# A four-layer kernel of attentions and feed-forward nets: one pipeline for the last net, values projected once, a lag of two steps, roots by pair on GpSimd

## The diff under test

In `mha` the context is loaded once and one values product takes a whole tile of 128 tokens, so there are four per group and one wait in place of eight and two; ScalarE's copies pick the sequences apart. The loads at the start are spread over two queues, with the keys' first. The last layer's attention also makes the ternary weights and the parts of the bias, an operation per step on VectorE and GpSimd. The second layer's attention is rewritten: its gathers read their offsets directly (`Fetched`, as `mha` has it), keys and values of four groups come first, and a group is finished in the step after the one that normalises it. In the mLSTM GpSimd makes the inverse roots of a pair of tiles by a power, VectorE adds the rows, the output's PSUM bank alternates by pair, the second half of the gates is chained during the first tiles, and the experts are loaded in six parts between keys. The last net is one pipeline from the statistics to the output; its tokens lie with a blank place at both ends of a sequence, and each tap's product takes one sequence of 64 tokens from there, so the shifted copies are gone.

```diff
 def mha(kit, tag, experts=None, ahead=None, ternary=None):
...
-        cT = [sb(f"cT{i}", [C, NB, 2, S]) for i in range(2)]
+        cT = [sb(f"cT{i}", [C, GROUP]) for i in range(2)]
...
+        weights = TernaryWeights(kit, *ternary, sb, sem) if ternary else None
...
-                for b in range(4):
-                    ins = nc.tensor.matmul(p_j[:, b * C:(b + 1) * C], cT[g % 2][:, half * 4 + b], W["Wv"][:, :], start=True, stop=True)
+                for t in range(GT):
+                    ins = nc.tensor.matmul(p_j[:, t * C:(t + 1) * C], cT[g % 2][:, t * P:(t + 1) * P], W["Wv"][:, :], start=True, stop=True)
...
+                if weights and 0 <= n - WEIGH_AT < weights.STEPS:
+                    weights.ternarise(v, n - WEIGH_AT)
...
 def attention(kit, tag, experts, ahead):
...
-        results = Results(kit, experts, sb, sem)
+        results = Fetched(kit, experts, sb, sem)
...
+            for g in range(EARLY):
+                keys(g)
+                values(g)
+            pe.wait_ge(rest_in, 16 * 4)
+            for n in range(NG + 1):
+                if live(n):
+                    turn_rows(n)
                 if live(n - 1):
...
+                    turn_weights(n - 1)
                 if live(n):
...
+                    queries(n)
                 if live(n - 1):
...
+                    attend(n - 1)
+                if live(n):
+                    scores(n)
+                if live(n - 1):
+                    output_bias(n - 1)
+                    output(n - 1)
+                if live(n) and EARLY + n < NG:
+                    keys(EARLY + n)
+                    values(EARLY + n)
...
 def mlstm(kit, tag, experts, ahead):
...
-            store(1)
-            load_experts(kit, sp, ahead)
             for g in range(2, NG):
                 keys(g)
                 forgets(g)
+                if g == 2:
+                    store(1)
+                load_experts(kit, sp, ahead, g - 2, PARTS)
...
+                pool.wait_ge(root_ready, k + 1)
+                nc.gpsimd.tensor_tensor(hr[:, k % RING], hv[:, k % RING], half_powers[:, :], ALU.pow).then_inc(scaled, 1)
...
+def last_layer(kit, attn, ffn, experts, out):
+
     with ExitStack() as st:
...
+        sb, _, _ = scoped(kit.nc, st, ffn)
+        q = Quantised(sb)
+        mha(kit, attn, experts, ternary=(ffn, q))
+        quantised_ffn(kit, ffn, q, out)
...
-                    nc.tensor.matmul(p_h[s][:, :], bias_rows[:, :], bias_parts[:, :], start=True, stop=False)
-                    for k in range(TAPS):
-                        ins = nc.tensor.matmul(p_h[s][:, :], xs[s][:, k, :], w1t[:, k, :], start=False, stop=(k == TAPS - 1))
...
+                nc.tensor.matmul(p_h[s][:, :], q.bias_rows[:, :], q.bias_parts[:, :], start=True, stop=False, skip_group_check=True)
+                for k in range(TAPS):
+                    for i in range(2):
+                        ins = nc.tensor.matmul(p_h[s][i * S:(i + 1) * S, :], xT[j // GT % 2][:, b + i, k:k + S], q.w1t[:, k, :], start=False, stop=(k == TAPS - 1),
+                                               skip_group_check=True)
...
+            for n in STEPS:
+                if n == STEPS[0]:
+                    spread(0)
...
+                if tile_of(n - 2):
+                    add(n - 2)
+                if tile_of(n + 1):
+                    quantise(n + 1)
+                for lead, work in ((10, spread), (9, center), (8, token_scale), (7, round_tokens)):
+                    g = group_at(n, lead)
+                    if g is not None and (g, lead) != (0, 10):
+                        work(g)
```

More of the change, by code:

```diff
@@ L251, in _ @@
             context(0)
[L252 to L256, removed]
+            sp.dma_start(W["Wk"][:, :], A[f"{tag}_Wk"]).then_inc(k_in, 16)
+            sp.dma_start(bias["bk"][:, :], column("bk")).then_inc(k_in, 16)
             context(1)
-            if inputs:
-                inputs.load_x(sp, range(1, NG))
             for g in range(NG):
                 keys(g)
+                if inputs and g == 0:
+                    inputs.load_x(sp, range(1, NG))
                 if g + 2 < NG:
@@ L304, in _ @@
                     inputs.lay_out(pool)
+                if weights and 0 <= n - WEIGH_AT < weights.SPLIT:
+                    weights.split_bias(pool, n - WEIGH_AT)
         @block.scalar
@@ L457, in _ @@
                     inverse_sums(n - 1)
+                if weights and n == WEIGH_AT + weights.SUMMED:
+                    weights.mean(v, p_o)
                 if tile(n + 1):
@@ L490, in weigh @@
                 if t == 0:
-                    pe.wait_ge(v_ready, 2 * g + 2)
+                    pe.wait_ge(v_ready, g + 1)
                 if j >= 1:
                     pe.wait_ge(o_ready, j)
+                if weights and j + 1 == WEIGH_AT + weights.SUMMED:
+                    weights.total(pe, p_o)
                 for h in range(2):
@@ L1109, in _ @@
             run(pe, -2, -2, D, step)
[L1112 to L1156, removed]
 def attention(kit, tag, experts, ahead):
@@ L1186, in attention @@
+        (s_ps, mx_ready, d_ready, e_ready, sums, p_ready, t_ps, pT_ready, a_ps, a_ready, y_ps, y_added) = (
+            sem(n) for n in "s_ps mx_ready d_ready e_ready sums p_ready t_ps pT_ready a_ps a_ready y_ps y_added".split())
         X = kit.X
-        results = Results(kit, experts, sb, sem)
+        results = Fetched(kit, experts, sb, sem)
         block = st.enter_context(nc.Block())
-        group, tiles = lambda n: bass.ds(n * GROUP, GROUP), lambda n: bass.ds(n * GT, GT)
-        def run(engine, step):
-            pipelined(engine, (-2, NG + 2), NG, step, 2, NG - 4)
+        live = lambda g: 0 <= g < NG
@@ L1210, in _ @@
-            run(sp, step)
+            sp.dma_start(bo[0:1, :], A[f"{tag}_bo"].rearrange("(a c) -> a c", a=1)).then_inc(bo_in, 16)
+            for g in range(2, EARLY):
+                context(g)
+            for n in range(PARTS):
+                if EARLY + n < NG:
+                    context(EARLY + n)
+                sp.wait_ge(qT_ready, n + 1)
+                load_experts(kit, sp, ahead, n, PARTS)
         @block.gpsimd
         def _(pool):
-            for g in range(2):
-                results.fetch(pool, g, g, lambda i, k: i >= k)
@@ L1391, in _, with keys, values @@
-            run(pe, step)
+            def keys(g):
+                pe.wait_ge(ctx_in[g % 2], 16 * (g // 2 + 1))
+                if g >= 1:
+                    pe.wait_ge(kT_ready, g)
+                nc.tensor.matmul(p_k[:, :], w["Wk"][:, :], cT[g % 2][:, :], start=True, stop=True).then_inc(k_ps, 1)
+            def values(g):
+                if g >= 1:
+                    pe.wait_ge(v_ready, g)
+                for j in range(PAIRS):
+                    for e in range(2):
+                        r, b, at = j % 2, 2 * j + e, (j // 2 * 2 + e) * C
+                        ins = nc.tensor.matmul(p_v[r * S:(r + 1) * S, at:at + C], cT[g % 2][:, b * S:(b + 1) * S], w["Wv"][:, :], start=True, stop=True)
+                ins.then_inc(v_ps, 1)
@@ new lines, in turn_rows, with queries @@
+            def turn_rows(g):
+                pe.wait_ge(xn_ready, g + 1)
+                if g >= 1:
+                    pe.wait_ge(qT_ready, g)
+                for j in range(GT):
+                    ins = nc.tensor.transpose(p_x[:, j * P:(j + 1) * P], xn[:, j, :], kit.ident[:, :])
+                ins.then_inc(xT_ps, 1)
+            def queries(g):
+                pe.wait_ge(xnT_ready, g + 1)
+                nc.tensor.matmul(p_x[:, :], w["Wq"][:, :], xnT[g % 2][:, :], start=True, stop=True).then_inc(q_ps, 1)
@@ new lines, in scores @@
+            def scores(g):
+                pe.wait_ge(qT_ready, g + 1)
+                pe.wait_ge(kT_ready, g + 1)
+                if g >= 1:
+                    pe.wait_ge(d_ready, g)
+                for b in range(NB):
+                    e, j = b % 2, b // 2
+                    ins = nc.tensor.matmul(p_s[e * S:(e + 1) * S, j * S:(j + 1) * S], QT[:, b * S:(b + 1) * S],
+                                           KT[:, g * GROUP + b * S:g * GROUP + (b + 1) * S], start=True, stop=True)
+                ins.then_inc(s_ps, 1)
@@ L1409, in mlstm @@
     NP = TILES // 2
-    RING = 8
-    BATCHES = ((0, 4), (4, 8), (8, 12), (12, 14), (14, NP))
-    ENDS = [last for _, last in BATCHES]
+    RING, PARTS = 8, NG - 2
     with ExitStack() as st:
@@ L1613, in _ @@
                 if g == 3:
-                    chain(0)
-            chain(1)
-            for n in range(-1, TILES + 4):
+                    forget_gates(0)
+                    soft_exponential(0)
+                    soft_logarithm(0)
+                    least(0)
+            forget_gates(1)
+            for n in range(-1, TILES + 5):
                 if n + 1 < TILES:
                     decays(n + 1)
+                if n == 0:
+                    soft_exponential(1)
+                if n == 7:
+                    least(1)
```

(97 more changed lines are left out.)

949 lines of the change are left out of this document (450 added, 499 removed).

## What the kernel has to compute

```python
x = x + L0_xattn(layernorm(x), ctx)   # 16 heads of 8 channels: q Wq, k Wk, v Wv, softmax, Wo
x = x + L0_ffn(layernorm(x))          # 8 experts 128 -> 512 -> 128, top 2 by softmax
x = x + L1_xattn(layernorm(x), ctx)   # one head of 128 channels, (q_in + attended) Wo
x = x + L1_ffn(layernorm(x))          # 16 experts with a capacity, top 2
x = x + L2_xattn(layernorm(x), ctx)   # mLSTM: 8 heads, D = exp(log_D - max), C = qk * D,
                                      # h = C v / max(|sum C|, exp(-max)); layernorm of h per head, * out_w
x = x + L2_ffn(layernorm(x))          # 8 experts and a fallback
x = x + L3_xattn(layernorm(x), ctx)   # as L0
x = x + L3_ffn(layernorm(x))          # the lines below
...
def bit_linear(x, w): return act_quant(x) @ weight_quant(w).T   # 8-bit tokens, ternary weights
h = bit_linear(x, w1)                 # 128 -> 512
h = silu(depthwise_conv1d(h, conv_w, conv_b))   # 3 taps along the sequence
return bit_linear(h, w2)              # 512 -> 128
```

## The kernel as it stood

| what | value |
|---|---|
| time, median of 3 | 1583.66 us |
| profiled execution: its time, its span | 1585.6 us, 1583.8 us |
| mean granted TensorE clock | 0.844 |
| busy in the span: TensorE, VectorE, ScalarE, GpSimd | 1194.6, 936.6, 722.0, 566.7 us |
| first layer: attention, experts (first instruction of GpSimd in the next stage) | to 199.6, to 405.7 us |
| second layer: attention, experts | to 527.8, to 760.1 us |
| third layer: mLSTM, experts | to 990.9, to 1214.5 us |
| last layer: attention, tokens and weights, products | to 1415.1, to 1471.1, to 1583.8 us |

### Its profile

The page is one execution under the profiler, slowest core; times in us unless marked ns, Lnnn a source line. Parts: engine busy times, 40 slices in busy tenths (PEclk is TensorE's granted clock), DMA queues, the critical chain, the costliest instruction groups (busy, mean ns, idle before and its releaser), DMA issues. The chain is left out here.

```text
span 1583.8 us, 33683 instructions
## 1 busy us (share of the span) xinstructions
PE 1194.6 (75%) x10495; PEld 937.5 (59%) x10499; DVE 936.6 (59%) x2901; ACT 722.0 (46%) x1400; POOL 566.7 (36%) x694
## 2 busy tenths in 40 slices
PE   4999856999279738999245884549997799942898
PEld 2666555999246628999123553539996466621454
DVE  2655456666376585666654454565665777648555
ACT  2555442666144405665144453405663455523355
POOL 2122113444572105443663033105443655113221
PEclk9999956999689658999677887559998799975899
DMA  4332011222245102223563410102223333110000
GB/s 111 74 93 69 8 54 28 70 70 64 74 139 202 56 1 58 69 69 63 124 122 73 162 30 3 54 1 68 68 70 87 79 68 68 14 43 0 11 20 23
DMA packets 151280, 101.26 MB, mean 64 GB/s; under 512 B 77569, under 2 KB 138370, under 8 KB 150722
## 3 DMA queue, kind: packets, MB, share of 16 engines
q1 hardware_dynamic: 135842, 63.10, 15.8%
q0 software_dynamic: 13312, 27.29, 7.5%
q10 hardware_dynamic: 2016, 9.47, 1.7%
HBM read 72.27 MB, written 23.86 MB: 61 GB/s over the span
## 5 line engine op out<-in xcount | busy, mean ns | idle before, releaser
L1032 POOL DMA_INDIRECT L_ffn_e_xin<-normed_rows,L_ffn_row_token x224 | 211.7, 945 | 362.4 <-PE L_ffn_e_p_x L1100 187.4
L1094 PE MATMUL L_ffn_e_p_h<-L_ffn_e_xT,L_ffn_e_w 128*128 128x128 f32 x1792 | 242.3, 280 | 0.0
L1069 DVE TENSOR_TENSOR L_ffn_e_hT<-L_ffn_e_p_h,L_ffn_w_b 128x512 f32<-128x512 f32 x224 | 155.0, 692 | 143.3 <-PE L_ffn_e_p_h L1094 142.9
L1106 PE MATMUL L_ffn_e_p_y<-L_ffn_w_w,L_ffn_e_hT 128*128 x1792 | 236.2, 275 | 0.0
L1094 PEld LDWEIGHTS L_ffn_e_p_h<-L_ffn_e_xT,L_ffn_e_w 128*128 128x128 f32 x1792 | 224.0, 196 | 0.0
L1106 PEld LDWEIGHTS L_ffn_e_p_y<-L_ffn_w_w,L_ffn_e_hT 128*128 128x128 f32 x1792 | 217.5, 192 | 0.1
L1056 ACT ACTIVATE L_ffn_e_hT<-L_ffn_e_hT 128x512 f32<-128x512 f32 x224 | 141.2, 631 | 164.1 <-DVE L_ffn_e_hT L1069 159.9
L1052 ACT ACTIVATE L_ffn_e_w<-L_ffn_w_w 128x512 f32 x224 | 137.4, 617 | 117.1 <-PEq L86 107.8
L1154 POOL DMA_INDIRECT L_xattn_rows<-expert_rows,L_xattn_where x128 | 125.8, 983 | 79.7 <-DVE L_xattn_where L1125 43.4
L395 DVE TENSOR_REDUCE L_xattn_mx<-L_xattn_p_s 128x16 f32<-128x1024 f32 x64 | 78.4, 1224 | 117.4 <-PE L_xattn_p_s L484 117.1
L2165 PE MATMUL L_ffn_m_p_h<-L_ffn_w1t,L_ffn_m_xs 128*128 128x512 f32 x192 | 89.4, 602 | 9.8 <-POOL L_ffn_m_xs L2095 9.7
(11 more groups left out here) (319 smaller groups left out, 2169.9 us busy)
## 6 DMA issues: line engine op xcount, KB each, us to landing
expert_rows<-L_ffn_e_y SPq DMA_DIRECT2D x224, 64.0 KB, 1.5
L_xattn_cT<-in_ctxT_dram SPq DMA_DIRECT2D x48, 256.0 KB, 3.5
normed_rows<-L_ffn_r_xn SPq DMA_DIRECT2D x24, 256.0 KB
L_ffn_w_w<-in_L_ffn_w_dram ACTq DMA_DIRECT2D x8, 768.0 KB, 5.1
L_ffn_w_w<-in_L_ffn_w_dram SPq DMA_DIRECT2D x2, 2304.0 KB, 11.0
L_xattn_Km<-L_xattn_KT SPq DMA_DIRECT2D x256, 16.0 KB
L_ffn_w_w<-in_L_ffn_w_dram SPq DMA_DIRECT2D x8, 512.0 KB, 5.2
L_xattn_c<-in_ctx_dram SPq DMA_DIRECT2D x16, 256.0 KB
```

The costliest lines, as they stand in the source:

```text
L1032: nc.gpsimd.indirect_dma_start(out=xin[:, i % D, :], out_offset=None, in_=kit.normed[:, :], in_offset=bass.IndirectOffsetOnAxis(ap=r.row_t ...
L1069: nc.vector.tensor_tensor(hT[s][:, :, :], p_h[s % 2][:, :].rearrange("p (k t) -> p k t", t=P), kit.B1[:, bass.ds(expert[u + 2], 1), :].squ ...
L1094: ins = nc.tensor.matmul(p_h[s % 2][:, k * P:(k + 1) * P], w1[s][:, k * P:(k + 1) * P], xT[:, s, :], start=True, stop=True)
L1106: ins = nc.tensor.matmul(p_y[s % 2][:, 0:C], hT[(s + 2) % D][:, k, :], kit.W2[:, bass.ds(expert[u], 1), k, :].squeeze(1), start=(k == 0), ...
```

## Timing with the edit

Run time went down by 3.5%.

The changed kernel takes 1529.13 us, the median of four runs (1525.67 to 1530.99); the kernel before 1583.74 us, the median of four. The ratio is 0.9651 (95% interval 0.9632 to 0.967): 54.6 us faster, where 91 were forecast. The profiled execution's span fell from 1583.8 to 1527.4 us, at a mean granted clock of 0.842 (before 0.844).

The account below looks back on a forecast made before the run. The prediction saw four stages leaving TensorE partly idle or loaded with needless work, the last net the largest term. 1583.7 - 45 - 20 - 14 - 12 = 1493 us, range 1455 to 1530.

Parts of the forecast that it names:

- 45 us from the last net: Last feed-forward net: one pipeline removes 45 of 59 idle us, by quantising tokens under the products and making weights earlier.
- 20 from the two fused attentions: First and last layers' attention: half the values products go, up to 25 us, of which 20 us counted.
- 14 from the second layer's attention: Second layer's attention: a lag of two short steps cuts GpSimd's 41.71 us idle after its last gather by 14 us.
- 12 from the mLSTM: Third layer's mLSTM: second gate chain moved into the first tiles and expert load split, 12 us less.
- the 14 us that the forecast gave it: Last net: the new pipeline's fill, its first group, estimated to need about 14 of the 59 idle us.
- the strongest rival named: Last net's hidden-product halves run serially, returning 89 us; with the second layer's 14 us back, 1596 us; slower given 0.05.
- the gathers still set the rate: Second layer's attention: gathers, not the engines' steps, were expected to keep setting the pace while the shorter lag saved 14 us.
- The forecast's rival: Second layer's attention: its steps, now one chain, give back 14 us; part of the 1596 us case; slower given 0.05.
- a stretch of 70 us: mLSTM, where the second half of the gates is chained: TensorE busy 43.92 of 70 us, basis of the 12 us term.
- the power by pair on GpSimd: mLSTM: this power adds work that fits under a pair of tiles; no gain counted for it.
- TensorE's 94% busy: Two fused attentions: TensorE busy 112.64 of 120 us, basis for expecting 20 us from halved values products.

## Review

### Why the prediction was right in its sign and wrong in its terms

The forecast was 1493 us: 45 us from the last net, 20 from the two fused attentions, 14 from the second layer's attention, 12 from the mLSTM. Measured were 1529.13 us against 1583.74. **The main cause of the 54.6 us is two stages that each gave 36.3 us, the one pipeline of the last net and the mLSTM; the second layer's attention gave 23.5 us of it back, because its new order of work makes a step one chain between VectorE and TensorE.** No term had its size, and the errors partly cancel. The forecast's range ended at 1530 us; that the time lies inside it, by less than 1 us, is luck, since the mLSTM gave three times its term.

- **The last net, 45 us forecast, 36.3 measured: right mechanism, mis-sized.** From the attention's last output addition (1406.4 before, 1386.3 after) to the first hidden product it was 65.9 us and is 16.8: 49.1 us gone, and the new start close to the 14 us that the forecast gave it. But before, a tile of products took 3.24 us, and now 3.60: 31 x 0.36 = 11 us back, and some 1.5 more at the first and the last tile. Of the 0.36, 0.11 is the turning (transposition) of the next tokens, which takes 0.45 us of every fourth tile, and 0.25 lies at the two ends of the split products, where the neighbouring products overlap them less. The forecast treated the products as unchanged. The two halves of a tap run side by side, as forecast: twelve of them take 2.79 us where six whole ones took 2.74. So the strongest rival named, the halves one after the other with 89 us lost, did not come. The Trainium skill, "TensorE: Matmul & The Clock Gate", section "Part 3: Packing small matmuls", says that products at different places in the array run at the same time; these numbers agree.
- **The second layer's attention, 14 us less forecast, 23.5 more measured: wrong step.** The step that failed was that a shorter lag shortens the stage while "the gathers still set the rate". The first output did come 16.4 us earlier, but from the first to the last it took 100.9 us in place of 61.1: gathers need 10 us a group, and the step became 15.4 us. VectorE took the next group's gathered rows, statistics and normalising only after it had waited for this group's output product, so TensorE idled 5 us for them, and GpSimd waited for free row tiles. With those operations, and ScalarE's root between them, moved ahead of the wait and nothing else altered, the stage took 120.8 us and the kernel 1503.93 us; with the whole old stage put back, 123.1 us and 1512.98 us. In the mended order the gathers do set the rate (64 in 79.9 us), but GpSimd idles 40.96 us behind the last one, before 41.71: the shorter lag brought next to nothing of the 14 us. With the expert load moved out of the stage, first to last output took 94.5 us, and 94.4 to 94.5 us in three kernels with it, so the DMA traffic is not the cause. The forecast's rival had this stage as one chain, but let it give back no more than the 14 us. The 23.5 us are those of one execution; in three others of the same stage it was 14.7 to 16.3.
- **The mLSTM, 12 us forecast, 36.3 measured: right parts, under-sized, and a part put at nothing.** The forecast counted a part of TensorE's idle time around the second gate chain, from a stretch of 70 us that held both this chain and the stall behind the expert load. The chain is worth 7.1 us: put back ahead of the tiles, it was 8.88 us from the forget gates to VectorE's first product of the scores, in place of 1.83. In the tiles the stage gained 19.1 us (77.4 in place of 96.4 from VectorE's first to its last product), and there two things held the loop before, as the rows below show.
  - The first is the load. SyncE's queue had the whole expert load ahead of the third group's keys, and TensorE waited 6.43 us for the rows behind them. VectorE then waited 6.73 us for its scores, and 3.44 us for the next ones, as TensorE, without a pause, worked at a clock of 0.51. The two pairs of tiles there took 8.6 us longer than two steady ones. With that order put back in the changed kernel, TensorE waits 19.1 us and the tiles take 19.0 us more; but there the queue's times give only 7.9 us to the load and the rest to a store that waits for the gate chain among the tiles.
  - The second is the roots in batches, for whose end the forecast counted nothing: it said only that the power by pair on GpSimd fits under a pair, which it does (2.92 us under 4.8). Three times among the tiles ScalarE loaded a table, 1.28 us, made a root of 0.35 us and loaded a table again, and VectorE waited 4.42 us for the decays behind it (the factor D of the reference, which ScalarE makes). The pairs of tiles there took 8.25 us in place of 4.7 to 5.0, the pairs behind two of them 6.2 to 6.4: some 13 us. This is read from the trace; the batches alone were not put back. From VectorE's last product to the stage's end it was 17.1 us in place of 22.1.
  - The last gathered row was added 89.1 us after the stage's start, before 94.2: 5.1 us more of the 36.3. The gathers of this stage, too, now read their offsets directly, but kernels with this same code took from 89.1 to 94.2 us for it, so this part is not shown to come from the change. In four other executions in which the stage was left as changed it took 195.6 to 200.8 us in all, a gain of 30 to 35 us.

  On the queue the Trainium skill, "DMA: Bandwidth & Descriptors", section "Queues, rings and completion order", says that each DMA engine takes a queue's descriptors in ring order; with the old order put back, TensorE went on at 907.14 us, behind the landing of the load's last part at 904.76, which agrees.
- **The fused attentions, 20 us forecast, 4.7 measured: wrong step.** The values fell from 40.2 to 19.7 us of product time and from 10.5 to 3.1 us of waits. But the forecast took TensorE's 94% busy for the rate of the loop, and a group in the first layer went only from 20.27 to 19.55 us, 2.4 us from the first to the last output. The other 8.3 of the 10.7 us there are the start: the first output is added at 44.2 us in place of 52.5. What of the new loading gives them was not tried. In the last layer first to last output took as long as before (145.6 us, 145.7 before), with the ternary weights now on VectorE, and the start lost 6 us; with the clearing of a key buffer moved back to where VectorE waits anyway, 5.2 us of the start came back, and 3.8 us of the stage. What ends a tile's step in these loops was not tried.

The kernel before, in the mLSTM's tiles: TensorE's wait for the rows behind the load, VectorE's two waits, then the first of the three batches of roots on ScalarE, and VectorE's wait behind it:

```profile
895.61 0.43 PE L1823 MATMUL L_xattn_p_d<-L_xattn_later,L_xattn_identb 64*64 64x256 bf16 x4 [6.43 <-DMA L_xattn_left<-L_xattn_rows_m]
...
897.86 0.69 DVE L1709 SCALAR_TENSOR_TENSOR L_xattn_Cm<-L_xattn_p_q,L_xattn_D 128x512 f32<-128x512 f32 x1 [6.73 <-PE L_xattn_p_q L1833]
901.99 0.69 DVE L1709 SCALAR_TENSOR_TENSOR L_xattn_Cm<-L_xattn_p_q,L_xattn_D 128x512 f32<-128x512 f32 x1 [3.44 <-PE L_xattn_p_q L1833]
...
911.20 1.28 ACT L1603 ACT_TABLE_LOAD   x1
912.49 0.35 ACT L1603 ACTIVATE L_xattn_hv<-L_xattn_hv,L_xattn_ln_eps 128x64 f32<-128x64 f32 x1
912.86 1.28 ACT L1586 ACT_TABLE_LOAD   x1
914.15 0.60 ACT L1586 ACTIVATE L_xattn_D<-L_xattn_p_d 128x512 f32<-128x512 f32 x1
...
914.78 0.69 DVE L1709 SCALAR_TENSOR_TENSOR L_xattn_Cm<-L_xattn_p_q,L_xattn_D 128x512 f32<-128x512 f32 x1 [4.42 <-ACT L_xattn_D L1586]
```

In sum the misses are +8.7, +37.5, -24.3 and +15.3 us: 37 us above the forecast, of which the untouched expert stages took back 2.6.

### What to carry to other kernels

In a pipeline with a lag, look at each engine's list for work that needs nothing new but stands behind a wait for this step's last result: moved ahead of that wait, it took a step from 15.4 us (14.3 in other executions) to 11.2 us here. Idle time at the end of a stage (41.71 us after the last gather) says how long the way through it is, not that fewer steps of lag shorten it: with the shorter lag and the mended order it was still 40.96 us. Ask which engine waits for which within the step. On one DMA queue, put what the next tile needs ahead of what only the next stage needs, or cut the latter into parts. A rare operation in another engine's list costs the loop more than its own time: a root of 0.35 us, with a table load of 1.28 us on either side, cost VectorE a wait of 4.42 us each time.

### What the runs showed of the hardware

A partly idle TensorE was also a slower one. In the changed second attention its granted clock was 0.64 on average (445 to 540 us), where the old form had 0.91 (430 to 510 us), and the stage's time went with the clock: in four executions of the same untouched stage, first to last output addition took 100.9, 94.4, 94.5 and 94.4 us. (The granted clock is 1.0 at 2.4 GHz and 0.5 at 1.2 GHz; a mean between them is a stretch spent partly at each.) The third, fourth and fifth step as windows, first of the kernel that has only the mLSTM's second gate chain put back, then of the changed kernel; PEclk is the granted clock:

```profile
core 0: us, PE busy (x) PEld busy (x) DVE busy (x) ACT busy (x) POOL busy (x), PEclk, DMA share, GB/s
469.26:482.06 12.80, 9.13 (x68) 5.09 (x66) 8.25 (x30) 6.56 (x10) 7.57 (x8) 0.87 0.24 69
482.06:496.69 14.63, 9.43 (x50) 5.92 (x50) 8.34 (x31) 5.70 (x8) 3.78 (x4) 0.65 0.53 197
496.69:509.30 12.61, 7.42 (x50) 4.43 (x50) 8.23 (x31) 3.97 (x7) 0.00 (x0) 0.73 0.25 103
```

```profile
468.02:483.93 15.91, 12.08 (x68) 7.29 (x66) 8.33 (x31) 7.42 (x10) 7.53 (x8) 0.69 0.39 129
483.93:498.88 14.95, 9.76 (x50) 6.12 (x50) 8.33 (x31) 4.83 (x7) 3.77 (x4) 0.64 0.36 122
498.88:514.50 15.62, 10.43 (x50) 6.68 (x50) 8.33 (x30) 4.83 (x7) 0.00 (x0) 0.58 0.19 76
```

The same steps took 12.80 us at 0.87 and 15.91 at 0.69, 12.61 at 0.73 and 15.62 at 0.58. VectorE is busy as long in both; TensorE's busy time, 2.95 and 3.01 us more, makes up nearly all of the difference. In the profiles with the stage untouched and its load in place it took 136.9 to 138.5 us, 14.7 to 16.3 more than before. So of the 23.5 us that the second attention lost in the profiled execution, 7.1 to 8.7 are not in the others, and 6.5 of these lie between the first and the last output, where this clock differs (0.67 against 0.70 on average). Why one execution gets the higher clock and another not is open.
